# The placing of the empty tiles in the tile table of an expert stage

**Trace summary.** The page is one execution under the profiler, slowest core; times in us unless marked ns, Lnnn a source line. Parts: engine busy times, 40 slices in busy tenths (PEclk is TensorE's granted clock), DMA queues, the critical chain, the costliest instruction groups (busy, mean ns, idle before and its releaser), DMA issues. The chain is left out here.

```text
span 1068.6 us, 23805 instructions
## 1 busy us (share of the span) xinstructions
PE 922.7 (86%) x6274; PEld 818.3 (77%) x6274; DVE 676.2 (63%) x2304; ACT 547.1 (51%) x1116; POOL 624.4 (58%) x495
## 2 busy tenths in 40 slices
PE   4898999999999996999789888851699999999980
PEld 3798998999999986998456566641599999898970
DVE  4976788888888787774676676764244444444440
ACT  2665666676666654554244454521355555454540
POOL 4644444555444535341327777777378878687776
PEclk9898999999999998999677786775799999999996
DMA  7443444454444404000212222222255555454443
GB/s 214 111 112 111 111 133 132 126 148 120 110 130 137 122 13 178 0 0 2 66 33 75 83 80 74 74 77 88 47 69 70 69 67 71 56 69 64 62 57 28
DMA packets 105130, 90.50 MB, mean 85 GB/s; under 512 B 11426, under 2 KB 97443, under 8 KB 104931
## 3 DMA queue, kind: packets, MB, share of 16 engines
q1 hardware_dynamic: 80002, 71.43, 24.3%
q0 software_dynamic: 24960, 18.11, 12.7%
q10 hardware_dynamic: 128, 0.53, 0.2%
HBM read 54.44 MB, written 37.85 MB: 86 GB/s over the span
## 5 line engine op out<-in xcount | busy, mean ns | idle before, releaser
L1734 POOL DMA_INDIRECT out<-d_y,d_numbers x144 | 231.9, 1610 | 74.5 <-issue 38.5
L348 POOL TENSOR_TENSOR a_kbd<-a_kfour,par 128x1232 fp32r<-128x1232 f32 x64 | 143.2, 2268 | 63.2 <-DMA a_kfour<-k_parts 63.2
L1800 ACT ACTIVATE d_hT<-d_psU,d_w 128x256 f32<-128x256 f32 x288 | 130.5, 473 | 79.7 <-PE d_psU L1840 75.5
L737 PEld LDWEIGHTS a_psO<-a_vx,a_probsT 128*128 128x128 f32 x1280 | 157.7, 196 | 16.4 <-issue 11.5
L737 PE MATMUL a_psO<-a_vx,a_probsT 128*128 128x72 f32 x1280 | 162.8, 275 | 5.8 <-DVE a_o L466 5.8
L1840 PE MATMUL d_psU<-d_xT,d_w 128*128 128x256 f32 x576 | 153.1, 390 | 9.6 <-DVE d_w L1756 6.5
L1849 PEld LDWEIGHTS d_psY<-d_w,d_hT 128*128 128x128 f32 x1152 | 152.6, 193 | 7.5
L1258 POOL DMA_INDIRECT rows<-c_drow,c_slot x128 | 124.2, 970 | 52.9 <-issue 34.5
L1849 PE MATMUL d_psY<-d_w,d_hT 128*128 128x128 f32 x1152 | 153.0, 277 | 0.0
L1840 PEld LDWEIGHTS d_psU<-d_xT,d_w 128*128 128x128 f32 x576 | 100.7, 195 | 20.1 <-issue 9.6
L597 ACT ACTIVATE a_probs<-a_shifted 128x616 f32<-128x616 f32 x128 | 91.3, 714 | 47.0 <-DVE a_shifted L454 46.7
(11 more groups left out here) (201 smaller groups left out, 1589.5 us busy)
## 6 DMA issues: line engine op xcount, KB each, us to landing
a_qfour<-q_parts SPq DMA_DIRECT2D x128, 128.0 KB, 2.8
a_kfour<-k_parts SPq DMA_DIRECT2D x64, 154.0 KB, 3.1
d_xt<-rows SPq DMA_DIRECT2D x72, 130.0 KB, 2.2
W<-weights SPq DMA_DIRECT2D x8, 578.0 KB, 7.7
X<-x_in SPq DMA_DIRECT2D x16, 256.0 KB, 3.2
q_parts<-a_qh SPq DMA_DIRECT2D x16, 256.0 KB, 3.5
q_parts<-a_ql SPq DMA_DIRECT2D x16, 256.0 KB, 3.1
out<-X SPq DMA_DIRECT2D x16, 256.0 KB
```

The costliest lines, as they stand in the source:

```text
L348: nc.gpsimd.tensor_tensor(kbd[p][:, b].rearrange("p j (h k) -> p j h k", k=KEYS), k4[:, :, b * KEYS:(b + 1) * KEYS].unsqueeze(2).to_broadc ...
L737: last = mm(psO[:, half * 128:half * 128 + VALUES], probsT[u % 2][:, c * 128:(c + 1) * 128], vx[p][:, c, 2 * b + half, 0:VALUES], start=c ...
L1734: nc.gpsimd.indirect_dma_start(out, bass.IndirectOffsetOnAxis(ap=numbers[k][:, j:j + 1].bitcast(U32), axis=0), y[k][:, j, :], None, comput ...
L1800: nc.scalar.activation(hT[k % 2][:, c, :], psU[c][:, 0:TT], ACT.Gelu, bias=w[k][:, 2 * FF + c:2 * FF + c + 1]).then_inc(gelu_done, 1)
```

**Starting point.**

- median of 3 runs: 1063.44 us (1058.15 to 1070.56)
- profiled execution, its own time: 1070.4 us
- its span: 1068.6 us
- mean granted clock of TensorE: 0.902
- PE busy: 922.7 us (86%)
- DVE busy: 676.2 us (63%)
- ACT busy: 547.1 us (51%)
- POOL busy: 624.4 us (58%)
- POOL, adds to the output, 144 of them: 231.9 us busy, 1610 ns each
- DMA of such an add, from issue to landing: 3.3 us (median)

**Computes.**

```python
def _L1_ffn_ref(x, w_up, w_down, b_up, b_down, w_router):
    logits = jnp.einsum('bsd,ed->bse', x, w_router)
    top_vals, top_idx = jax.lax.top_k(logits, 2)
    router_weights = jax.nn.softmax(top_vals, axis=-1)
    up = jnp.einsum('eud,bsd->bseu', w_up, x) + b_up
    h = jax.nn.gelu(up, approximate=False)
    down = jnp.einsum('edu,bseu->bsed', w_down, h) + b_down
    sel = jnp.take_along_axis(down, top_idx[..., None], axis=2)
    return jnp.einsum('bskd,bsk->bsd', sel, router_weights)
# x = x + _L1_ffn_ref(_layernorm(x), ...)
```

**Modification.** The table is worked out in another way. With s the number of tiles without tokens, the tiles of expert e start min(e, s) places later, so that one tile without tokens stands ahead of each of the experts 1 to s (while s is at most 7). Such a tile takes the weights of the expert behind it and a part of the zero rows of its own. Only the first tiles of experts above s are marked to wait for the tile just before. The table takes 37 steps on VectorE in place of 31, each of which waits for the one before. The expert stage's own code is as it was, and it still runs through 72 tiles.

```diff
@@ -1017,7 +1017,7 @@
                 over_groups(pe, step)
 
 
-STEPS = 31
+STEPS = 37
 
 
 def tile_table(nc, stack, sem, P, padding, rows, fill, table):
@@ -1039,7 +1039,13 @@
     begun = sb("t_begun", [128, E])
     cand = sb("t_cand", [128, E])
     entry = sb("t_entry", [128, 2])
-    first_tile = sb("t_first_tile", [128, E + 1])
+    first_tile = sb("t_first_tile", [128, E])
+    spares = sb("t_spares", [128, 1])
+    moved = sb("t_moved", [128, E])
+    finished = sb("t_finished", [128, 1])
+    busy = sb("t_busy", [128, 1])
+    close = sb("t_close", [128, E])
+    any_first = sb("t_any_first", [128, 1])
     before = sb("t_before", [128, 1])
     beforei = sb("t_beforei", [128, 1], I32)
     is_first = sb("t_is_first", [128, 1], I32)
@@ -1070,26 +1076,32 @@
         do(v.memset(ones[:], 1.0))
         do(v.tensor_tensor_scan(ends[:], ones[:], ntiles[:], 0.0, ALU.mult, ALU.add))
         do(v.tensor_tensor(begins[:], ends[:], ntiles[:], ALU.subtract))
+        do(v.tensor_scalar(spares[:], ends[:, E - 1:E], -1.0, float(TILES), ALU.mult, ALU.add))
+        do(v.tensor_scalar(moved[:], P("eidx"), spares[:, 0:1], None, ALU.min))
+        do(v.tensor_tensor(begins[:], begins[:], moved[:], ALU.add))
+        do(v.tensor_tensor(ends[:], ends[:], moved[:], ALU.add))
 
         do(v.tensor_scalar(past[:], ends[:], P("part"), None, ALU.is_le))
         do(v.tensor_scalar(begun[:], begins[:], P("part"), None, ALU.is_le))
-        do(v.tensor_reduce(entry[:, 0:1], past[:], AX_X, ALU.add))
-        do(v.tensor_scalar(entry[:, 0:1], entry[:, 0:1], float(E - 1), None, ALU.min))
         do(v.tensor_tensor(begun[:], begun[:], past[:], ALU.subtract))
+        do(v.tensor_reduce(finished[:], past[:], AX_X, ALU.add))
+        do(v.tensor_reduce(busy[:], begun[:], AX_X, ALU.add))
+        do(v.tensor_scalar(entry[:, 0:1], finished[:], float(E - 1), None, ALU.min))
         do(v.tensor_scalar(cand[:], begins[:], P("part"), -float(TT), ALU.subtract, ALU.mult))
         do(v.tensor_tensor(cand[:], cand[:], first[:], ALU.add))
         do(v.tensor_tensor(cand[:], cand[:], begun[:], ALU.mult))
         do(v.tensor_reduce(entry[:, 1:2], cand[:], AX_X, ALU.add))
-        do(v.tensor_scalar(spare[:], ends[:, E - 1:E], P("part"), -float(TT), ALU.subtract, ALU.mult))
-        do(v.tensor_scalar(spare[:], spare[:], float(SPARE), None, ALU.add))
-        do(v.tensor_tensor(spare[:], spare[:], past[:, E - 1:E], ALU.mult))
+        do(v.tensor_scalar(spare[:], finished[:], float(TT), float(SPARE - TT), ALU.mult, ALU.add))
+        do(v.tensor_scalar(busy[:], busy[:], -1.0, 1.0, ALU.mult, ALU.add))
+        do(v.tensor_tensor(spare[:], spare[:], busy[:], ALU.mult))
         do(v.tensor_tensor(entry[:, 1:2], entry[:, 1:2], spare[:], ALU.add))
         do(v.tensor_copy(entryi[:, 0:2], entry[:]))
 
-        do(v.tensor_tensor(first_tile[:, 0:E], begins[:], begun[:], ALU.mult))
-        do(v.tensor_tensor(first_tile[:, E:E + 1], past[:, E - 1:E], ends[:, E - 1:E], ALU.mult))
-        do(v.tensor_reduce(before[:], first_tile[:], AX_X, ALU.add))
-        do(v.tensor_scalar(is_first[:], before[:], P("part"), None, ALU.is_equal))
+        do(v.tensor_scalar(first_tile[:], begins[:], P("part"), None, ALU.is_equal))
+        do(v.tensor_scalar(close[:], P("eidx"), spares[:, 0:1], None, ALU.is_gt))
+        do(v.tensor_tensor(first_tile[:], first_tile[:], close[:], ALU.mult))
+        do(v.tensor_reduce(any_first[:], first_tile[:], AX_X, ALU.max))
+        do(v.tensor_copy(is_first[:], any_first[:]))
         do(v.tensor_scalar(before[:], P("part"), float(DEEP - 1), None, ALU.add))
         do(v.tensor_copy(beforei[:], before[:]))
```

**Predicted.** The prediction took GpSimd's adds, at nearly TensorE's pace in the expert stage, to set the end: 13.5 + 5 - 1.2 = 17.3 us off 1063.4 gives 1046 us, 8 times in 10 within 1039 to 1053.

**After the run.** Faster: a run takes 1.3% less time than it did.

| | before | after |
|---|---|---|
| median | 1067.0 us of 6 runs (1056.8 to 1073.7) | 1048.7 us of 6 runs (1044.3 to 1056.4) |
| ratio | | 0.9869, 95% interval 0.9825 to 0.9913 |
| profiled execution, its own time / its span | 1070.4 / 1068.6 us | 1047.9 / 1046.2 us |
| first add / last add of the expert stage | 770.23 / 1061.87 us | 766.20 / 1039.40 us |
| first to last add | 291.6 us | 273.2 us |

The changed kernel is faster, by 1.3% (0.9 to 1.8%) by the ratio; the medians differ by 18.3 us. The ratios here leave out runs more than 1.5% above the fastest of their kernel, which takes some off the upper end of the kernel before (all its runs spread over 1054.6 to 1079.1 us) and none off that of the changed kernel, so its gain comes out smaller by the ratios than by the medians.

The account below looks back on a forecast made before the run.

Parts of the forecast that it names:

- six waits fewer on GpSimd: Expert stage: experts 1 to 5 and the empty block lose their gaps on GpSimd; 6 x 2.25 = 13.5 us saved.
- the gaps all lie on the path: Expert stage: GpSimd never catches up, so all six removed gaps, 13.5 us, lie on the path that sets the end.
- let TensorE stop once four buffers no longer hide the gaps: Expert stage: GpSimd's gaps add up until TensorE stops too, with 27.85 of 30 us busy.
- 5 us of stretched adds: Expert stage, GpSimd: of 8 us of stretched adds, most behind the third gap, 5 us go away too.
- The strongest rival: Expert stage: every second add takes 1.89 us, 4.04 us a tile, so 1065 us in all; no chance of its own given.
- six more steps of the table: Working out the table: six more steps at 0.2 us each give back 1.2 us.
- a gain of 17.3 us: Whole kernel: 13.5 us of gaps plus 5 us of stretched adds less 1.2 us of table steps, taken off 1063.4 us.

**Why the prediction was right in its mechanism and too large in its size.**

**The main cause: six waits fewer on GpSimd.** An add into the output takes GpSimd 1.86 us to issue, and its data land 3.3 us after the issue. At the first tile of an expert, and at the first of the empty tiles, GpSimd waited for the adds of the tile just before to land, which showed as a gap of 2.4 to 2.6 us in place of 0.30. With an empty tile ahead of an expert, the tile just before adds to rows of its own, the wait isn't needed, and the gap went: eight gaps became two, 6 x 2.25 = 13.5 us, and 5.2 us of longer adds went with them. Left in their new places but with the wait put back at all experts, the same empty tiles brought nothing: 1067.6 us, ratio 1.0038 (0.9998 to 1.0078) to the kernel before. So it is the waits, and not the order of the tiles.

The Trainium skill, page "DMA: Bandwidth & Descriptors", section "Rules for kernel authors", says why the wait was there at all: an accumulating DMA reads its destination and writes it later, and another accumulate that lands in between is lost, so the earlier one's semaphore has to be waited for. No run here leaves such a wait out between two tiles that can meet in a row.

**That the gaps all lie on the path: right.** GpSimd goes at 3.72 us for a tile and TensorE at 3.74, so neither can catch up with a delay. It looked as if the first gaps might be free, since TensorE had no idle time before the third of them. Two gaps added back at experts 1 and 2 made the time from first to last add 278.0 us, two at experts 4 and 5 276.2 us, against 273.2 and 275.0 without: early ones are paid too, though with the two at experts 1 and 2 TensorE was busy for 255.00 of 255 us (765 to 1020 us). The prediction let TensorE stop once four buffers no longer hide the gaps; that came with seven or eight gaps and not with four, and the gaps are paid either way, as GpSimd ends last.

**That 5 us of stretched adds would go as well: right.** The adds were busy for 7.9 us beyond 1.555 us each before (8.8 in a second trace), and for 2.7 and 3.6 us after. It goes with the backlog: with seven or eight gaps VectorE waited 39 to 51 us for landed adds and the stretch was 6.4 to 10.1 us, with two or four gaps 0 to 6.8 us and 1.3 to 3.6 us. What the longer adds meet is VectorE's copy of an expert's weights. Over all eight traces 205 adds took more than 1.62 us; 8 of them are the first add of a trace, and 196 of the other 197 overlap such a copy. Where the copy started within 0.45 us behind the start of the add (308 times), no add took more than 1.60 us and no copy more than 0.80; where it started 0.5 to 1.2 us behind it, most adds took 1.71 to 2.07 us. The backlog moves copies from the one place to the other: 31 and 24 copies fell within the first 0.45 us of an add in the two traces of the kernel before, 50 and 49 in those of the changed kernel. No run took the copies away, so that they are the cause rests on this coincidence. In the trace of the changed kernel, an add that starts while VectorE copies weights takes 2.04 us, and one that starts just ahead of such a copy 1.55:

```profile
981.36 0.76 DVE L1768 COPY d_w<-W 128x1156 f32 x1 [0.42 <-issue]
981.51 2.04 POOL L1746 DMA_INDIRECT out<-d_y,d_numbers  x1 [0.30 <-issue]
```

```profile
932.80 1.55 POOL L1746 DMA_INDIRECT out<-d_y,d_numbers  x1 [0.30 <-DVE d_y L1784]
932.87 0.76 DVE L1768 COPY d_w<-W 128x1156 f32 x1 [0.35 <-issue]
```

The Trainium skill, page "SBUF — State Buffer", section "Who interferes with whom", states that GpSimd and VectorE share a pair of ports, that a copy within SBUF can take it for the whole instruction, and that the second to issue fully blocks. The trace agrees in part: the add of the first pair lost 0.49 us where 0.61 us of the copy were left, but in the second pair the add took 1.55 us and the copy 0.76 us, and neither waited for the other.

**The strongest rival, that moved phases stretch every second add to 1.89 us and eat the gain: it did not come.** In the two traces of the changed kernel 14 and 15 of the 144 adds took more than 1.62 us; in the kernel before it was 35 and 43.

**That six more steps of the table cost 1.2 us: right.** 8.21 us from the first step to the last in place of 6.96, so 1.25 us.

**What failed: the step from the terms to the median.** The prediction added up a gain of 17.3 us from one profiled execution, took it off 1063.4 us, the median of three runs, and drew a range of 7 us to either side. Each term came out in the traces: 13.5 us for the gaps, 5.2 for the longer adds, 1.25 for the table. The two traces of each kernel average 292.3 and 274.1 us from first to last add, 18.2 us less, and 17.0 us with the longer table; the whole executions traced average 16.9 us less. Over all 52 runs of the kernel before the median is 1065.6 us, over all 18 of the changed kernel 1051.2 us: 14.4 us, 1.3%. So the start of 1063.4 was 2 us too low and the gain 3 us too large, and 1046 us missed 1051.2 by both. The ratios say the same, 0.987 and 0.990 where 17.3 us off 1063.4 are 0.984.

The start was no firm ground: the three runs behind it spread over 12 us, and the execution that the terms were read from was the slowest of them, 7 us above their median. The kernel before measured against itself came out at 1.0051 (1.0002 to 1.0100), off by over a third of the gain. Drawing at random again from the 52 and 18 runs puts the difference of the medians between 12 and 18 us, 19 times in 20, so chance alone can make up the 3 us.

The spread is made ahead of the expert stage, at least in the traces: in eight of them the first add came between 758.0 and 771.4 us, and in two traces of the very same kernel 12.3 us apart. It goes with TensorE's granted clock: of the kernel before, the runs with a mean of 0.907 or more have a median of 1059.4 us, those with 0.897 or less 1070.8 us (15 and 17 of the 46 runs with a clock on record). Whether the clock makes the spread or only goes with it, and whether the 3 us between the traces' account and the medians are chance or a part of the gain given back in runs without a trace, stays open.

**What to carry to other kernels.**

When the engine that ends last has no slack, because the one that feeds it goes at the same pace, a wait on it is paid in full wherever it lies, even where buffers still hide it from the other; count the gaps on the timeline and multiply. Work that has to be done anyway but depends on nothing (padding, empty tiles) is worth most where two dependent pieces would meet: put between them it lets the first land, and the wait can be dropped. And before a range is set around a sum from one trace, look at how far the runs of the kernel before lie apart, as a sum can be right in the traces and still be 3 us off the medians.

**What the runs showed of the hardware.**

- An indirect DMA that adds 128 rows of 128 numbers takes GpSimd 1.55 us, and 0.30 us pass before the next: 1.86 us an add, in all eight traces, where no copy of VectorE stretches it. Waiting for the adds of the tile just before to land costs 2.1 to 2.3 us on top.
- The same add costs GpSimd the same whether its rows are scattered over the tokens or lie one behind the other in the padding: in the kernel before the ten adds of the empty tiles, from 1045.09 us on, took 1.55 to 1.61 us each beside a median of 1556 ns over all, and moving the empty tiles changed nothing by itself.
- The stretch of adds is not in proportion to the gaps: 1.3 to 3.6 us with two or four gaps, 6.4 to 10.1 us with seven or eight.
- What an add and a copy of 128x1156 numbers on VectorE (0.76 us) cost each other depends on which starts when: nothing when the copy starts within 0.45 us behind the add (308 times), up to 0.52 us for the add when it starts 0.5 to 1.2 us behind it, and up to 0.57 us when the add starts inside the copy.
